# Reordering a cross-attention pipeline: dependents pulled apart on VectorE, a small product moved there from GpSimd, GpSimd's passes turned round, one normalisation a step later, transposes inside projections

## The chip, the core and the metric

The program runs on one core of a Trainium2 chip. TensorE multiplies into PSUM, VectorE and ScalarE read PSUM and SBUF, GpSimd reads and writes SBUF alone, SyncE issues the transfers. The metric is the device time of one execution in microseconds (us).

## The reference

Four sequences of 2048 rows of 512 (`x`) attend to 77 rows of 384 each (`ctx_768`):

```
Q = layer_norm(x @ W_text + b_text) * g1 + beta1
V = ctx @ W_audio + b_audio
K = layer_norm(V) * g2 + beta2
alpha = softmax(Q @ K.T / sqrt(512))
out = layer_norm((alpha @ V) @ W_out + b_out + x) * g_out + beta_out
```

## The kernel before

The weights are folded first, up to about 48 us: after that one projection of `x` gives the scores, the squared norm and the mean that the first layer norm needs, and `V @ W_out` is one small matrix for each sequence. Everything is fp32, split into a rounded part (`hi`) and a rest (`lo`).

The rows are then worked through in 32 steps of 256 rows, two tiles (t = 0, 1) of 128 rows in each. The work of a step is spread over the engines and over some six steps: in the pass b of its `body` an engine works on the newest tiles (lag 0) and on tiles that are 1 to 6 steps older. The order on each engine is written out by hand. Semaphores tie the engines together, and nothing reorders the instructions at run time. VectorE, ScalarE and GpSimd have their steps unrolled; TensorE and SyncE loop. The stages of a step, with the names that the rows show:

- TensorE transposes `xs` into `psT`, the one bank for this (lag 0, `transpose_x`); ScalarE rounds it to `x_hi` (`hi_part`), VectorE takes the rest `x_lo` (`lo_part`). Only then may the next transposes overwrite `psT`.
- TensorE projects into `psY` (lag 1, `project`): 8 matmuls on `x_hi`, 2 and then 4 on `x_lo`. VectorE adds up the scores in two parts (`part_of_scores` writes `sc_part`, `scores_and_quad` writes `sc`, which lies in the rows of `xs`, and then the quadratic form into `stat`, as `waste_dve`).
- VectorE prepares `stat_eps` (`guard`), GpSimd takes it to the power -1/2 (`rstd`): four columns, two for the first layer norm of lag 2, two for the last one of lag 4.
- VectorE makes `logits` and `neg_max` (lag 2, `shifted_logits`), ScalarE exponentiates (`exponentials`) and rounds into `parts` (`prob_round`), VectorE takes the rest (`prob_rest`) and `inv_sum`. TensorE transposes `parts` into `psE`, in the middle of the second projection.
- TensorE multiplies the probabilities with the values (lag 3, `mix`, into `psO`, the one bank for this), VectorE adds the residual (`residual`, `hid`), ScalarE squares with a sum (`square`).
- `shift2` is the pair of products mean times `rstd`, for both tiles of lag 4: 128x2 elements. ScalarE normalises with it (`normalise`, `zs`), GpSimd multiplies by `gain` (`gain_of`) and adds `shift` (`shift_of`), a pass of 128x512 each. SyncE stores tiles of lag 6.

Each `body` names the order. On GpSimd it is now: `rstd`, `shift2`, gain and shift of tile 1 of lag 5, gain and shift of tile 0 of lag 4. After the loop the last steps stand written out by hand, with tiles on their own (`last_logits`, `score_guard`, `sums_of` and others on VectorE; `inverse_root`, `mean_shift`, `late_gain`, `late_shift` on GpSimd).

Of the kernel before, what the change touches and what calls it, by code (L numbers as in the profile page):

```python
# [25 lines left out]
ALU = mybir.AluOpType  # L26
ACT = mybir.ActivationFunctionType
# [6 lines left out]
def cross_attention(nc, x, ctx, w_text, b_text, w_audio, b_audio, w_out, b_out,  # L34
# [8 lines left out]
    T = 2  # L43
# [20 lines left out]
    with ExitStack() as stack:  # L64
# [321 lines left out]
        def _(pool):  # L386
# [79 lines left out]
            def body(b, i, live):  # L466

                if live(2) or live(4):
                    wait_if_positive(pool, stat_ready, 1, i, b - 1)
                    nc.gpsimd.tensor_tensor(rstd[:, b, :], stat_eps[:, b, :], neg_half[:], ALU.pow).then_inc(rstd_ready, 1)  # L470
                if live(4):
                    q = (b - 4) % B
                    wait_if_positive(pool, rstd_ready, 1, i, b - 1)
                    nc.gpsimd.tensor_tensor(shift2[:, q, :], sc[:, q, :, NX], rstd[:, b, T:2 * T], ALU.mult).then_inc(shift2_ready, 1)
                if live(5):
                    gain_of(b, i, 1, 5)
                    shift_of(b, i, 1, 5)
                if live(4):
                    gain_of(b, i, 0, 4)
                    shift_of(b, i, 0, 4)  # L480

# [3 lines left out]
            def inverse_root(n, q, at, w):  # L485
                pool.wait_ge(stat_ready, n)
                nc.gpsimd.tensor_tensor(rstd[:, q, at:at + w], stat_eps[:, q, at:at + w], neg_half[:, 0:w], ALU.pow).then_inc(rstd_ready, 1)

            def mean_shift(n, j):
                pool.wait_ge(rstd_ready, n)  # L490
                nc.gpsimd.tensor_tensor(shift2[:, j % B, :], sc[:, j % B, :, NX], rstd[:, j % B, T:2 * T], ALU.mult).then_inc(shift2_ready, 1)

# [8 lines left out]
            inverse_root(STEPS - 1, (LAST + 1) % B, 0, 2 * T)  # L501
            mean_shift(STEPS - 1, LAST - 3)
            late_gain(LAST - 4, 1)
# [3 lines left out]
            inverse_root(STEPS + 1, (LAST + 2) % B, 1, 2 * T - 1)  # L507
            mean_shift(STEPS + 1, LAST - 2)
            late_shift(LAST - 3, 0)
# [10 lines left out]
        def _(act):  # L520
# [132 lines left out]

            def normalise(b, i, t):

                q = (b - 4) % B
                wait_if_positive(act, shift2_ready, 1, i, b - 3)
                stored = i + (b - 4) // B
                if t == 0 and (not isinstance(stored, int) or stored > 0):
                    act.wait_ge(out_stored[q], 16 * stored)  # L660
                nc.scalar.activation(zs[:, q, t, :], hid[:, b % 2, t, :], ACT.Identity,  # L661
                                     bias=shift2[:, q, t:t + 1], scale=rstd[:, b, T + t:T + t + 1]).then_inc(z_ready, 1)

# [22 lines left out]
            def body(b, i, live):  # L686
                if live(0):
                    hi_part(b, i, 0)
                if live(3):
                    square(b, i, 0)  # L690
                if live(4):
                    normalise(b, i, 0)
                if live(2):
                    exponentials(b, i)
                    prob_round(b, i)
                if live(0):
                    hi_part(b, i, 1)
                if live(2):
                    parts_out(b, i)
                if live(3):  # L700
                    square(b, i, 1)
                if live(4):
                    normalise(b, i, 1)

# [38 lines left out]

            params(GAIN_P, gain, x_lo_ready, T * STEPS, gain_p_ready)
            square(0, END, 0)
            normalise(0, END, 0)
# [24 lines left out]
        def _(dve):  # L771
# [198 lines left out]
            def residual(b, i, t):  # L970
# [6 lines left out]
                                               xs[:, q, t, :], ALU.mult, ALU.add).then_inc(hid_ready, 1)  # L977

            def shifted_logits(b, i):
                q = (b - 2) % B  # L980
                wait_if_positive(dve, rstd_ready, 1, i, b - 1)
                wait_if_positive(dve, sc_ready, T, i, T * (b - 2) + T)
                wait_if_positive(dve, prob_ready, T, i, T * (b - 4) + T)
                for t in range(T):
                    nc.vector.scalar_tensor_tensor(logits[:, b % 2, t, :], sc[:, q, t, 1:1 + S], rstd[:, b, t:t + 1],  # L985
                                                   score_d[:, q, :], ALU.mult, ALU.add).then_inc(logits_ready, 1)
                wait_if_positive(dve, logits_ready, T, i, T * (b - 2) + T)
                nc.vector.reduce_max(neg_max[:, q, :], logits[:, b % 2, :, :], axis=AX_X, negate=True).then_inc(max_ready, 1)  # L988
# [12 lines left out]
            def body(b, i, live):  # L1001
                if live(2):
                    scores_and_quad(b - 1, i, 1)
                if live(2) or live(4):
                    guard(b, i, live)
                if live(3):
                    residual(b, i, 0)
                if live(0):
                    lo_part(b, i, 0)
                if live(2):  # L1010
                    shifted_logits(b, i)
                if live(1):
                    part_of_scores(b, i, 0)
                    scores_and_quad(b, i, 0)
                if live(2):
                    prob_rest(b, i)
                if live(3):
                    residual(b, i, 1)
                if live(0):
                    lo_part(b, i, 1)  # L1020
                if live(2):
                    inverse_sum(b, i)
                if live(1):
                    part_of_scores(b, i, 1)

# [69 lines left out]
            shifted_logits(0, END)  # L1095
            part_of_scores(0, END, 0)
            scores_and_quad(0, END, 0)
            prob_rest(0, END)
            score_guard(0, 1, T * LAST + 1)
# [6 lines left out]
            gained(LAST - 2, 1)  # L1106
            last_rest(0)
            last_logits(1)
            scaled(LAST - 2, 1, STEPS + 1, 1)
# [16 lines left out]
        def _(pe):  # L1126
# [179 lines left out]

            def project(b, i, t, between=None):

# [8 lines left out]
                for n in range(2 * KD):  # L1317
                    k, right = n // 2, n % 2
                    if first and k == KD - 1 and right == 0:
                        pe.wait_ge(m_lo, KD)  # L1320
                    to = B_AT + right * HALF
                    nc.tensor.matmul(psY[:, t, to:to + HALF], x_hi[:, par, t, k * P:(k + 1) * P],  # L1322
# [26 lines left out]
            def body(b, i, live):  # L1349
                if isinstance(i, int) and (i, b) == (0, 2):  # L1350
                    constant(1, D_BANK)
                if live(0):
                    transpose_x(b, i, 0)
                if live(3):
                    mix(b, i, 0, 3)
                if live(1):
                    project(b, i, 0)
                if live(3):
                    mix(b, i, 1, 3)
                if live(0):  # L1360
                    transpose_x(b, i, 1)
                if live(1):
                    project(b, i, 1, transpose_prob if live(2) else None)

# [67 lines left out]
```

## Time and profile before

| | us |
|---|---|
| three runs | 271.63, 271.93, 275.46 (median 271.93) |
| the profiled execution | 271.35 |
| its span, first to last instruction | 269.6 |

Busy time in the span: TensorE 257.3 us (95%), VectorE 238.0 (88%), GpSimd 209.3 (78%), ScalarE 202.1 (75%). The mean granted TensorE clock is 0.993. Between 80 and 240 us, where all stages run, a stretch of 10 us holds 10.0 us of TensorE, 9.4 to 9.5 of VectorE, 9.6 to 9.7 of GpSimd and 8.1 to 8.8 of ScalarE: four engines that are nearly full say little about which wait ends last, so the order within a step has to be read.

### The profile page before, as it was taken

The numbers are of one execution on the slowest core, as the hardware profiler recorded it, in microseconds if no ns is written. First come the engines' busy times: TensorE is split into PE (matmuls) and PEld (weight loads), VectorE is DVE, ScalarE is ACT, GpSimd is POOL, SyncE is SP. The second block draws the span as 40 slices with busy tenths as digits, with TensorE's granted clock in tenths as the row PEclk, the third lists the DMA queues.
The fourth block names the chain that finished last, engine by engine and source line by source line (L and its number), as shares of the span: only waits on it lengthen the run. The fifth ranks groups of instructions, "written<-read, shape, count | busy, mean of one in ns | idle before, by whom it ended". The sixth has DMA issues, their size and how long they took to land.

```text
span 269.6 us, 5946 instructions
## 1 busy us (share of the span) xinstructions
PE 257.3 (95%) x1667; PEld 232.3 (86%) x1667; DVE 238.0 (88%) x719; ACT 202.1 (75%) x516; POOL 209.3 (78%) x232
## 2 busy tenths in 40 slices
PE   7899999999999999999999999999999999999970
PEld 6678868899999999999999999989999999999830
DVE  3858479879999999999999999899999999999894
ACT  3775267246788888888888888888888888888981
POOL 6075630011599999999999999999999999999985
PEclk9999999999999999999999999999999999999997
DMA  6905199332225445444454444544444444444217
GB/s 203 317 30 186 42 340 347 108 126 91 79 77 189 163 175 172 165 160 163 158 163 169 168 163 153 161 156 156 157 157 157 156 156 156 156 158 168 94 49 272
DMA packets 19456, 43.25 MB, mean 160 GB/s; under 512 B 2050, under 2 KB 2382, under 8 KB 19434
## 3 DMA queue, kind: packets, MB, share of 16 engines
q1 hardware_dynamic: 18810, 41.96, 46.0%
q10 hardware_dynamic: 624, 1.06, 1.2%
q14 instruction: 16, 0.13, 0.2%
q8 instruction: 6, 0.10, 0.1%
HBM read 21.19 MB, written 16.78 MB: 141 GB/s over the span
## 4 chain that ended last, share of the span: by engine, by line
DVE 63%; PE 14%; issue 10%; POOL 5%; ACT 2%; DMA 2%; SPq 1%; DVEq 0%; POOLq 0%; ACTq 0%
DVE x_lo L854 13%; DVE hid L976 13%; DVE waste_dve L956 12%; DVE xs L954 5%; DVE logits L985 5%; DVE neg_max L988 3%; DVE sc_part L946 3%; DMA zs<-in_ctx_dram 2%; DVE parts L998 2%; PE psY L1145 2%; PE psT L1220 1%; DVE stat L956 1%; PE psY L1220 1%; PE psT L1170 1%; POOL zs L464 1%
## 5 line engine op out<-in xcount | busy, mean ns | idle before, releaser
L1322 PE MATMUL psY<-proj,x_hi 128*128 128x336 f32 x512 | 92.4, 322 | 0.0
L1322 PEld LDWEIGHTS psY<-proj,x_hi 128*128 128x128 f32 x512 | 80.8, 188 | 2.8
L464 POOL TENSOR_TENSOR zs<-zs,shift 128x512 f32<-128x512 f32 x55 | 71.0, 1291 | 4.3
L458 POOL TENSOR_TENSOR zs<-zs,gain 128x512 f32<-128x512 f32 x55 | 70.9, 1289 | 1.0 <-ACT zs L661 1.0
L470 POOL TENSOR_TENSOR rstd<-stat_eps,neg_half 128x4 f32<-128x4 f32 x30 | 30.5, 1017 | 32.2 <-DVE stat_eps L968 32.2
L1333 PE MATMUL psY<-proj,x_lo 128*128 128x336 f32 (+1 forms) x256 | 50.5, 319 | 0.0
L956 DVE CUSTOM_DVE_ANT_0 waste_dve<-psY,xs,sums 128x515 bf16<-128x515 f32 x64 | 48.4, 757 | 2.2
L650 ACT ACTIVATE waste_act<-hid,xs 128x512 bf16<-128x512 f32 x60 | 43.0, 717 | 8.6 <-DVE hid L976 8.6
L661 ACT ACTIVATE zs<-hid,shift,rstd 128x512 f32<-128x512 f32 x59 | 47.5, 805 | 0.0
L976 DVE SCALAR_TENSOR_TENSOR hid<-psO,inv_sum,xs 128x512 f32<-128x512 f32 x60 | 44.8, 746 | 0.1
L854 DVE TENSOR_TENSOR x_lo<-psT,x_hi 128x512 fp32r<-128x512 f32 x64 | 43.5, 680 | 0.7 <-ACT x_hi L619 0.5
L619 ACT ACTIVATE x_hi<-psT 128x512 fp32r<-128x512 f32 x64 | 37.6, 588 | 5.7 <-PE psT L1253 5.7
L1253 PE MATMUL psT<-ident,xs 128*128 128x128 f32 x256 | 40.1, 279 | 0.4
L1333 PEld LDWEIGHTS psY<-proj,x_lo 128*128 128x128 f32 x256 | 39.0, 189 | 0.0
L1253 PEld LDWEIGHTS psT<-ident,xs 128*128 128x128 f32 x256 | 29.5, 140 | 10.6 <-DVE x_lo L854 5.0
L684 ACT ACTIVATE parts_t<-psE 128x512 fp32r<-128x512 f32 x31 | 18.6, 599 | 22.5 <-PE psE L1304 22.5
L1345 PE MATMUL psO<-wo_hi,parts_t 128*128 128x512 f32 x60 | 26.7, 445 | 0.1
L1345 PE MATMUL psO<-wo_lo,parts_t 103*128 103x512 f32 x60 | 23.7, 394 | 0.0
L1326 PEld LDWEIGHTS psY<-proj,x_lo 128*128 128x128 f32 x128 | 22.1, 188 | 0.0
L954 DVE TENSOR_TENSOR xs<-psY,sc_part 128x79 f32<-128x79 f32 x64 | 15.4, 240 | 7.5 <-PE psY L1333 0.7
L1326 PE MATMUL psY<-proj,x_lo 128*128 128x256 f32 (+1 forms) x128 | 21.7, 251 | 0.0
L670 ACT ACTIVATE psD<-logits,neg_max 128x77 f32<-128x77 f32 x62 | 19.1, 309 | 2.3 <-DVE neg_max L988 2.3
(264 smaller groups left out, 418.3 us busy)
## 6 DMA issues: line engine op xcount, KB each, us to landing
xs<-in_x_dram SPq DMA_DIRECT2D x64, 256.0 KB, 3.0
out_dram<-zs SPq DMA_DIRECT2D x29, 512.0 KB, 3.9
proj<-proj SPq DMA_DIRECT2D x4, 768.0 KB, 8.5
out_dram<-zs SPq DMA_DIRECT2D x6, 256.0 KB, 2.1
xs<-in_L_xattn_W_text_dram SPq DMA_DIRECT2D x4, 256.0 KB, 3.6
xs<-in_L_xattn_W_out_dram SPq DMA_DIRECT2D x2, 512.0 KB, 4.3
wa<-in_L_xattn_W_audio_dram SPq DMA_DIRECT2D x1, 768.0 KB, 6.3
zs<-in_ctx_dram SPq DMA_DIRECT2D x1, 462.0 KB
```

What stands on the lines that cost most here:

```text
L458: nc.gpsimd.tensor_tensor(zs[:, q, t, :], zs[:, q, t, :], gain[:], ALU.mult).then_inc(zg_ready, 1)
L464: nc.gpsimd.tensor_tensor(zs[:, q, t, :], zs[:, q, t, :], shift[:], ALU.add).then_inc(out_ready, 1)
L650: nc.scalar.activation(waste_act[:, t, :], hid[:, (b - 3) % 2, t, :], ACT.Square, bias=sc[:, q, t, NX:NX + 1], accum_out=stat[:, (b + 1) % ...
L661: nc.scalar.activation(zs[:, q, t, :], hid[:, b % 2, t, :], ACT.Identity, bias=shift2[:, q, t:t + 1], scale=rstd[:, b, T + t:T + t + 1]).t ...
L854: nc.vector.tensor_tensor(x_lo[:, b % 2, t, :], psT[:], f32(x_hi[:, b % 2, t, :]), ALU.subtract).then_inc(x_lo_ready, 1)
L956: nc.vector.tensor_tensor_reduce(out=waste_dve[:, t, 0:QUAD_W], in0=psY[:, t, QUAD_AT:QUAD_AT + QUAD_W], in1=xs_rows[:, q, t, X_AT - 1:X_A ...
L976: nc.vector.scalar_tensor_tensor(hid[:, (b - 3) % 2, t, :], psO[:], inv_sum[:, q, t:t + 1], xs[:, q, t, :], ALU.mult, ALU.add).then_inc(hi ...
L1253: last = nc.tensor.transpose(psT[:, k * P:(k + 1) * P], xs[:, b, t, k * P:(k + 1) * P], ident[:])
L1322: nc.tensor.matmul(psY[:, t, to:to + HALF], x_hi[:, par, t, k * P:(k + 1) * P], proj[:, q, k, right * HALF:(right + 1) * HALF], start=(k = ...
L1326: last = nc.tensor.matmul(psY[:, t, B_AT + SW + k * P:512], x_lo[:, par, t, k * P:(k + 1) * P], proj[:, q, k, SW + k * P:HALF], start=Fals ...
L1333: last = nc.tensor.matmul(psY[:, t, 512 + skip:512 + HALF], x_lo[:, par, t, k * P:(k + 1) * P], proj[:, q, k, HALF + skip:ROW_W], start=Fa ...
L1345: last = nc.tensor.matmul(psO[:], parts_t[0:rows, (b - lag) % 2, t, n, :], v[0:rows, q, :], start=(n == 0), stop=(n == 1))
```

## The change

- VectorE: the row maximum (`largest`) is taken out of `shifted_logits` and stands after the first `part_of_scores`; `inverse_sum` moves ahead of `prob_rest`; the second `part_of_scores` moves ahead of the second `lo_part`. `mean_shift`, the product that makes `shift2`, moves from GpSimd to VectorE, after the first `scores_and_quad`.
- GpSimd: without `shift2`; the order is `rstd`, shift of tile 0 of lag 5, gain and shift of tile 1 of lag 5, gain of tile 0 of lag 4. Shift of tile 0 so comes a step later.
- ScalarE: tile 1 is normalised a step later (lag 5), right after the first `hi_part`; tile 0 is normalised after the second `hi_part`, behind the exponentials.
- TensorE: the transposes of tile 0 and the first `mix` stand inside the first projection, after 2 of its matmuls; the transposes of tile 1 inside the second one, after 3.
- The written-out ends follow. There ScalarE keeps `normalise(0, END, 0)` ahead of `exponentials(0, END)`.

```diff
 # GpSimd, body
-                if live(4):
-                    q = (b - 4) % B
-                    wait_if_positive(pool, rstd_ready, 1, i, b - 1)
-                    nc.gpsimd.tensor_tensor(shift2[:, q, :], sc[:, q, :, NX], rstd[:, b, T:2 * T], ALU.mult).then_inc(shift2_ready, 1)
                 if live(5):
+                    shift_of(b, i, 0, 5)
                     gain_of(b, i, 1, 5)
                     shift_of(b, i, 1, 5)
                 if live(4):
                     gain_of(b, i, 0, 4)
-                    shift_of(b, i, 0, 4)
 # GpSimd, the end
             inverse_root(STEPS - 1, (LAST + 1) % B, 0, 2 * T)
-            mean_shift(STEPS - 1, LAST - 3)
+            late_shift(LAST - 4, 0)
             late_gain(LAST - 4, 1)
...
             inverse_root(STEPS + 1, (LAST + 2) % B, 1, 2 * T - 1)
-            mean_shift(STEPS + 1, LAST - 2)
             late_shift(LAST - 3, 0)
 # ScalarE, body
                     hi_part(b, i, 0)
+                if live(5):
+                    normalise(b, i, 1, 5)
                 if live(3):
                     square(b, i, 0)
-                if live(4):
-                    normalise(b, i, 0)
...
                     hi_part(b, i, 1)
+                if live(4):
+                    normalise(b, i, 0)
...
-                if live(4):
-                    normalise(b, i, 1)
 # ScalarE, the end
+            normalise(0, END, 1, 5)
             square(0, END, 0)
             normalise(0, END, 0)
             exponentials(0, END)
 # VectorE
+            def mean_shift(n, j):
+                dve.wait_ge(rstd_ready, n)
+                nc.vector.tensor_tensor(shift2[:, j % B, :], sc[:, j % B, :, NX], rstd[:, j % B, T:2 * T], ALU.mult).then_inc(shift2_ready, 1)
...
                     part_of_scores(b, i, 0)
+                if live(2):
+                    largest(b, i)
+                if live(1):
                     scores_and_quad(b, i, 0)
+                if live(4):
+                    mean_shift(B * i + b - 1, B * i + b - 4)
                 if live(2):
+                    inverse_sum(b, i)
                     prob_rest(b, i)
                 if live(3):
                     residual(b, i, 1)
+                if live(1):
+                    part_of_scores(b, i, 1)
                 if live(0):
                     lo_part(b, i, 1)
-                if live(2):
-                    inverse_sum(b, i)
-                if live(1):
-                    part_of_scores(b, i, 1)
 # VectorE, the end
             part_of_scores(0, END, 0)
+            largest(0, END)
             scores_and_quad(0, END, 0)
+            mean_shift(STEPS - 1, LAST - 3)
             prob_rest(0, END)
...
             last_rest(0)
+            mean_shift(STEPS + 1, LAST - 2)
             last_logits(1)
 # TensorE
-                if live(0):
-                    transpose_x(b, i, 0)
-                if live(3):
-                    mix(b, i, 0, 3)
+                def fill(t):
+                    transpose_x(b, i, t)
+                    if t == 0 and live(3):
+                        mix(b, i, 0, 3)
                 if live(1):
-                    project(b, i, 0)
+                    project(b, i, 0, within=lambda: fill(0), at=2)
                 if live(3):
                     mix(b, i, 1, 3)
-                if live(0):
-                    transpose_x(b, i, 1)
                 if live(1):
-                    project(b, i, 1, transpose_prob if live(2) else None)
+                    project(b, i, 1, transpose_prob if live(2) else None, within=lambda: fill(1), at=3)
```

## Rows read from the trace of the kernel before

**Rows 1.** One line by source: VectorE's `guard`, once a step; shortest, median, longest.
```profile
L968 DVE SCALAR_TENSOR_TENSOR stat_eps<-stat,psD x31: 157/159/161, 55.2 to 250.1; 128x4 f32<-128x4 f32 x31
```

**Rows 2.** Timeline of VectorE over one step: start, duration, engine, line, operation, out<-in.
```profile
152.19 0.16 DVE L968 SCALAR_TENSOR_TENSOR stat_eps<-stat,psD 128x4 f32<-128x4 f32 x1
152.30 0.75 DVE L976 SCALAR_TENSOR_TENSOR hid<-psO,inv_sum,xs 128x512 f32<-128x512 f32 x1
...
153.57 0.49 DVE L985 SCALAR_TENSOR_TENSOR logits<-xs,rstd,psD 128x77 f32<-128x77 f32 x2
154.09 0.32 DVE L988 TENSOR_REDUCE neg_max<-logits 128x2 f32<-128x154 f32 x1
154.32 0.23 DVE L946 TENSOR_TENSOR sc_part<-psY,score_c 128x79 f32<-128x79 f32 x1
154.66 0.24 DVE L954 TENSOR_TENSOR xs<-psY,sc_part 128x79 f32<-128x79 f32 x1
154.93 0.76 DVE L956 CUSTOM_DVE_ANT_0 waste_dve<-psY,xs,sums 128x515 bf16<-128x515 f32 x1
...
155.66 0.26 DVE L997 TENSOR_TENSOR parts<-psD,parts 128x102 fp32r<-128x102 f32 x1
...
156.62 0.68 DVE L854 TENSOR_TENSOR x_lo<-psT,x_hi 128x512 fp32r<-128x512 f32 x1
...
157.61 0.24 DVE L954 TENSOR_TENSOR xs<-psY,sc_part 128x79 f32<-128x79 f32 x1
...
158.69 0.16 DVE L968 SCALAR_TENSOR_TENSOR stat_eps<-stat,psD 128x4 f32<-128x4 f32 x1
```

**Rows 3.** Timeline of ScalarE in the same step.
```profile
153.09 0.72 ACT L650 ACTIVATE waste_act<-hid,xs 128x512 bf16<-128x512 f32 x1 [0.23 <-DVE hid L976]
...
153.81 0.80 ACT L661 ACTIVATE zs<-hid,shift,rstd 128x512 f32<-128x512 f32 x1
154.52 0.31 ACT L670 ACTIVATE psD<-logits,neg_max 128x77 f32<-128x77 f32 x1
```

**Rows 4.** Timeline of GpSimd in the same step.
```profile
152.43 1.02 POOL L470 TENSOR_TENSOR rstd<-stat_eps,neg_half 128x4 f32<-128x4 f32 x1
153.53 0.19 POOL L474 TENSOR_TENSOR shift<-xs,rstd 128x2 f32<-128x2 f32 x1
153.67 1.29 POOL L458 TENSOR_TENSOR zs<-zs,gain 128x512 f32<-128x512 f32 x1
```

**Rows 5.** Timeline of TensorE where the next step begins.
```profile
157.35 0.66 PE L1253 MATMUL psT<-ident,xs 128*128 128x128 f32 x4
...
158.08 0.39 PE L1345 MATMUL psO<-wo_lo,parts_t 103*128 103x512 f32 x1
```

**Rows 6.** Timelines at the end: `sums_of` on VectorE twice, and a GpSimd pass.
```profile
256.68 0.15 DVE L1073 TENSOR_TENSOR mean_sum<-xs,prob_sum 128x2 f32<-128x2 f32 x1
...
259.98 0.46 DVE L1073 TENSOR_TENSOR mean_sum<-xs,prob_sum 128x2 f32<-128x2 f32 x1
```
```profile
259.16 1.26 POOL L495 TENSOR_TENSOR zs<-zs,gain 128x512 f32<-128x512 f32 x1
```

**Rows 7.** Timelines of the end, VectorE and GpSimd.
```profile
250.05 0.16 DVE L968 SCALAR_TENSOR_TENSOR stat_eps<-stat,psD 128x4 f32<-128x4 f32 x1
...
253.51 0.26 DVE L997 TENSOR_TENSOR parts<-psD,parts 128x102 fp32r<-128x102 f32 x1
...
254.72 0.29 DVE L1081 SCALAR_TENSOR_TENSOR logits<-xs,rstd,psD 128x77 f32<-128x77 f32 x1
...
257.85 0.28 DVE L1081 SCALAR_TENSOR_TENSOR logits<-xs,rstd,psD 128x77 f32<-128x77 f32 x1
```
```profile
257.92 1.28 POOL L499 TENSOR_TENSOR zs<-zs,shift 128x512 f32<-128x512 f32 x1
```

**Rows 8.** Timelines while weights are folded: VectorE and GpSimd start almost together.
```profile
18.12 0.68 DVE L830 CUSTOM_DVE_ANT_0 waste_dve<-xs,bt_rows 128x512 bf16<-128x512 f32 x1
```
```profile
18.14 1.79 POOL L418 TENSOR_TENSOR wo_lo<-xs,wo_hi 128x512 fp32r<-128x512 f32 x1
```

More of the change, by code:

```diff
@@ L487, in inverse_root @@
                 nc.gpsimd.tensor_tensor(rstd[:, q, at:at + w], stat_eps[:, q, at:at + w], neg_half[:, 0:w], ALU.pow).then_inc(rstd_ready, 1)
-            def mean_shift(n, j):
-                pool.wait_ge(rstd_ready, n)
-                nc.gpsimd.tensor_tensor(shift2[:, j % B, :], sc[:, j % B, :, NX], rstd[:, j % B, T:2 * T], ALU.mult).then_inc(shift2_ready, 1)
             def late_gain(j, t):
@@ L652, in square, with normalise @@
                                      accum_out=stat[:, (b + 1) % B, T + t:T + t + 1]).then_inc(sq_ready, 1)
[L654 to L658, printed above, removed]
+            def normalise(b, i, t, lag=4):
+                q = (b - lag) % B
+                wait_if_positive(act, shift2_ready, 1, i, b - lag + 1)
+                stored = i + (b - lag) // B
                 if t == 0 and (not isinstance(stored, int) or stored > 0):
                     act.wait_ge(out_stored[q], 16 * stored)
-                nc.scalar.activation(zs[:, q, t, :], hid[:, b % 2, t, :], ACT.Identity,
-                                     bias=shift2[:, q, t:t + 1], scale=rstd[:, b, T + t:T + t + 1]).then_inc(z_ready, 1)
+                nc.scalar.activation(zs[:, q, t, :], hid[:, q % 2, t, :], ACT.Identity,
+                                     bias=shift2[:, q, t:t + 1], scale=rstd[:, q, T + t:T + t + 1]).then_inc(z_ready, 1)
             def exponentials(b, i):
@@ L986, in shifted_logits, with largest @@
                                                    score_d[:, q, :], ALU.mult, ALU.add).then_inc(logits_ready, 1)
+            def largest(b, i):
+                q = (b - 2) % B
                 wait_if_positive(dve, logits_ready, T, i, T * (b - 2) + T)
@@ L1305, in transpose_prob, with project @@
                 last.then_inc(probT_psum, 1)
-            def project(b, i, t, between=None):
+            def project(b, i, t, between=None, within=None, at=None):
                 q, par = (b - 1) % B, (b - 1) % 2
@@ L1320, in project @@
                         pe.wait_ge(m_lo, KD)
+                    if n == at:
+                        within()
                     to = B_AT + right * HALF
```

## The prediction

> **What bounds the kernel now.** The first view is the group of one instruction that comes once a step: `stat_eps` comes 31 times from 55.2 to 250.1 us, 6.50 us a step [rows 1], and 30 such steps are 195 of the 269.6 us. The second is the timeline of VectorE over one step, 152.19 to 158.69 [rows 2], read for the gaps. Where the next instruction doesn't need the one before it, it starts 0.08 to 0.09 us before that one's recorded end (`neg_max` 154.09 + 0.32, then 154.32); where it does, 0.03 to 0.11 us after it (`sc_part` 154.32 + 0.23, then `xs` 154.66). VectorE has hardly another pause. The third view is ScalarE's timeline: the square waits for `hid`, the normalisation of tile 0 follows, and only then come the exponentials, at 154.52 [rows 3], which hold `parts` at 155.66 [rows 2]. So the step is a ring: `hid`, square, normalisation, exponentials, `parts`, the rest of VectorE's step, `stat_eps`, `hid`. GpSimd is as full: `rstd` begins 0.24 after `stat_eps`, and four passes of 1.29, `rstd` 1.02 and the slot of `shift2` (153.45 to 153.67) fill 6.4 to 6.5 us [rows 4].
>
> **VectorE's dependents.** Two gaps after `sc_part` (0.11 each becomes an overlap of 0.08) and the one ahead of `neg_max` (0.03 becomes 0.08) are worth 0.19 + 0.19 + 0.11 = 0.49 us of VectorE's own time [rows 2]. The moved instructions keep their durations.
>
> **ScalarE.** Without the normalisation between square and exponentials (153.81 to 154.52 [rows 3]) the exponentials follow `neg_max` alone. The order is then no part of the ring; normalising tile 1 a step on costs nothing while ScalarE is busy some 8.5 of 10 us.
>
> **TensorE.** No matmul is added or removed. The transposes no longer open a step by waiting for `x_lo` (156.62 + 0.68 = 157.30, transposes 157.35 [rows 2, 5]); two matmuls go first. But `mix` of tile 0 stays behind them, and `hid` behind `mix`: its second matmul begins 0.73 after the transposes and lands 0.39 later [rows 5], 1.20 after `x_lo` ended with the wake-ups. This makes a ring of its own: 1.20; `hid` to `logits` 1.27; the `logits` pair 0.41 and `sc_part` 0.15 without the gap; `neg_max` to the exponentials 0.35 (0.32 and a wake-up); exponentials to `parts` 1.14; `parts` to `x_lo` 0.96 with `sc_part` 0.15 between; `x_lo` 0.68 [rows 2, 3]. The sum is 6.31 us: what the step would be if nothing else held it, 0.19 under the present one. Bounds from both sides are 6.25 (the transposes' start hidden) and 6.40 (two of the overlaps absent).
>
> **The shift pair.** As an instruction it is small: 0.15 us, 0.07 from start to start. It frees 0.22 us on GpSimd [rows 4], and the turned order another 0.1. What decides is where its operands lie. The means lie in the rows of `xs`, `rstd` in SBUF too: two SBUF inputs. Every VectorE instruction of the present step takes at most one tensor from SBUF (the other is `psY`, `psT`, `psO` or `psD` [rows 2]). After the loop `mean_sum` has the very form of the pair, 128x2 from `xs` and another SBUF tile: it took 0.15 at 256.68, with GpSimd idle, and 0.46 at 259.98, inside a GpSimd pass that ran from 259.16 to 260.42 [rows 6]. It ended 0.02 after that pass; less its own 0.15 it began 0.13 before the pass's end. The trace shows the same twice more (21.68 and 262.26), each time to that 0.13. So I take it that the pair stands still until the GpSimd pass in progress is all but over, and VectorE, which is in order, with it.
>
> The Trainium skill, "SBUF — State Buffer", section "Who interferes with whom", says that a VectorE instruction with two SBUF inputs contends with a GpSimd instruction that reads SBUF, as they share a read port. The trace agrees: 0.46 against 0.15 us [rows 6].
>
> Where does the pair fall? Count from `stat_eps`. `rstd` at 0.24; shift of tile 0 0.99 later (1.02 less an overlap of 0.03); gain of tile 1 1.24 after that (a pass to the next, 257.92 to 259.16 [rows 6, 7]), so from 2.47 to 3.76, with the port free at 3.63. VectorE: `hid` 0.11, `neg_max` 1.83 later (1.27 + 0.41 + 0.15), `xs` 0.23, quadratic form 0.27, and 0.68 of that: the pair is due at 3.12, always in that gain pass, since `stat_eps` starts both. It is held for 0.5 us. From 3.63: pair 0.08, `inv_sum` 0.07, `parts` to `x_lo` 0.96 + 0.15, `x_lo` to `xs` 0.60, `xs` to `stat_eps` 1.08 [rows 2] make **6.57**, in place of 6.50 now. Unrounded starts would put it 0.02 to 0.03 lower, so 6.55, with 6.48 and 6.62 as bounds. What the other edits free is spent as waiting: VectorE has 0.5 us less to do and stands still for 0.5.
>
> **The ends.** In the written-out end ScalarE keeps the normalisation of tile 0 ahead of the exponentials, and this now needs the pair, which is held. Pair done at 250.05 + 3.63 + 0.15 = 253.83, normalisation at 253.87, exponentials 0.71 later, `parts` 1.14 later: 255.72 where it was 253.51 [rows 3, 7], and the next tile's `logits` (254.72) fall behind by about 2.1, GpSimd's `rstd` for it likewise. The second pair waits for an `rstd` behind which GpSimd at once starts a pass of 1.28 (a place that `shift2` held so far, the pass began at 257.92 [rows 7]); held to its end, it delays the `logits` of 257.85 by another 1.0, of which some 0.1 is slack there and 0.3 comes back, as `mean_sum` no longer meets a pass [rows 6]. Together +2.7, between +1.5 (first pair not held) and +3.5. At the start GpSimd is empty, the first two or three steps gain 0.1 each: -0.3.
>
> **The sum.** 27 steps with all stages by +0.05 make +1.4; -0.3; +2.7: +3.8 us. The profiled execution of 271.35 becomes 275.1; the median of the runs shown lies 0.6 higher, so **275.7**, 1.4% more. Two per cent, about what a measurement of this kernel tells from no change, is 5.4 us: under 266.5 is faster, over 277.4 slower.
>
> **Rivals.** *The pair is not held*, 2 elements being read between a pass's reads. Then the ring through `mix` stands, 6.31: 29 steps by -0.19 are -5.5, hitches of VectorE that stay give back 0.4, the end costs 1.5: 271.93 - 3.6 = 268.3. For it speaks only that GpSimd's pauses are not shown in such a place; against it are three held instructions of three [rows 6]. Chance 0.12. *The pair loses the port again*: GpSimd's shift of tile 1 is next, 0.08 after gain; if that goes first, the pair stands for 1.37 more in each step, 27 by 1.4 above the forecast: 313. It decides as soon as GpSimd takes the port ahead of a waiting VectorE. Against it: at 18.12 VectorE began as one pass was ending, kept its 0.68, and GpSimd's next pass, begun at 18.14, took 1.79 in place of 1.29 [rows 4, 8]. Chance 0.05. *Pulling apart buys nothing*: the overlaps in `x_lo` and behind fall away, the step is 6.64: 278. Chance 0.04; the starts of rows 2 speak against it.
>
> The Trainium skill has that last one as a rule: "VectorE: DVE Perf Modes", section "The DRAIN you can't avoid", holds that a semaphore between chained VectorE operations costs nothing extra. The rows differ: -0.09 without a dependence against +0.11 with one [rows 2].
>
> **How the numbers follow.** The forecast has 0.74; its own range is 271.5 to 279 (steps of 6.48 to 6.62 and the end's bounds, not all at once). The remaining 0.05 lies between the first rival and it, with a hold shorter than 0.5. The range that holds 8 in 10 reaches down to the first rival: 268.0 to 279.0. Faster by over 2% needs steps under 6.31 and no loss at the end: 0.03. Slower by over 2%: the second and third rival and the top of the forecast, 0.20. Same: 0.77.
>
> **What the profile would show.** Right: the line of `mean_shift` on VectorE with a mean of some 0.6 us in the steps, ending just behind a gain pass of GpSimd, `stat_eps` 6.5 to 6.6 apart, exponentials right behind `neg_max`, GpSimd waiting some 0.2 us for `stat_eps` in each step, and the end 2 to 3 us longer than 19.6 us after the last `stat_eps`. Wrong: `mean_shift` at 0.15 and steps of 6.3, with `hid` waiting for `mix`. What would break the forecast is a shift in phase between GpSimd and VectorE, so that the pair meets another pass or none.

## The result, and the profile after

| | before | after |
|---|---|---|
| median of 20 runs each | 272.22 us | 274.81 us (274.12 to 278.12) |
| ratio | | 1.0112, 95% interval 1.0087 to 1.0137 |

The change makes the kernel 1.1% slower, about 3 us; the forecast was 275.7, 1.4%. The ratio is taken from the fast runs alone, so it isn't the quotient of the two medians, which is 1.0095.

The profiled execution of after took 278.12, with a span of 276.4; it is a long one, as its first `stat_eps` comes 2.8 us later than in the profile of before, 58.0 against 55.2 [rows 1]. In the other profiles below that point lies anywhere between 54.4 and 57.6. The run with ScalarE's end in another order has the code of after up to the end, and there it comes at 55.9, so those 2.8 us belong to that execution and not to the change. From there on the two can be compared. First the lines of `stat_eps` and of the pair by source (shortest, median, longest in ns, first and last start in us):

```profile
L960 DVE SCALAR_TENSOR_TENSOR stat_eps<-stat,psD x31: 157/159/161, 58.0 to 253.6; 128x4 f32<-128x4 f32 x31
L973 DVE TENSOR_TENSOR shift<-xs,rstd x30: 153/552/1112, 73.7 to 264.0; 128x2 f32<-128x2 f32 x30
```

Thirty steps take 195.65 us where they took 194.85 (253.63 - 57.98 and 250.05 - 55.20, starts to the hundredth), 0.8 more. The first two, in which not all stages run, take 6.20 and 6.32; one, in which TensorE stood 0.48 us waiting for a load of `xs`, is a hitch of 7.00; the others lie at 6.51 to 6.56. A pair alone takes 0.15, the median here is 0.55. The timelines of one step, VectorE, then GpSimd, ScalarE and TensorE (start, duration, engine, line, operation):

```profile
155.78 0.16 DVE L960 SCALAR_TENSOR_TENSOR stat_eps<-stat,psD 128x4 f32<-128x4 f32 x1
156.02 0.75 DVE L968 SCALAR_TENSOR_TENSOR hid<-psO,inv_sum,xs 128x512 f32<-128x512 f32 x1
...
157.84 0.30 DVE L987 TENSOR_REDUCE neg_max<-logits 128x2 f32<-128x154 f32 x1
...
159.00 0.55 DVE L973 TENSOR_TENSOR shift<-xs,rstd 128x2 f32<-128x2 f32 x1
...
162.29 0.16 DVE L960 SCALAR_TENSOR_TENSOR stat_eps<-stat,psD 128x4 f32<-128x4 f32 x1
```
```profile
158.25 1.29 POOL L458 TENSOR_TENSOR zs<-zs,gain 128x512 f32<-128x512 f32 x1
159.62 1.29 POOL L464 TENSOR_TENSOR zs<-zs,shift 128x512 f32<-128x512 f32 x1
```
```profile
158.18 0.33 ACT L661 ACTIVATE psD<-logits,neg_max 128x77 f32<-128x77 f32 x1 [0.56 <-DVE neg_max L987]
```
```profile
155.58 0.40 PE L1353 MATMUL psO<-wo_lo,parts_t 103*128 103x512 f32 x1
```

Read VectorE's rows and GpSimd's side by side. The pair is due at 159.00, 3.22 us after `stat_eps`, while GpSimd's gain pass runs from 158.25 to 159.54; it ends at 159.55. GpSimd's next pass starts only at 159.62. The exponentials follow `neg_max` and have idled 0.56 before it, so ScalarE's order is out of the ring, and still the step is no shorter: 162.29 - 155.78 = 6.51. `hid` starts 0.24 after `stat_eps` where it started at 0.11 [rows 2], as the second matmul of `mix` ends only at 155.98. So VectorE waits for the `mix` here too, but that only brings it later to a pair that is held to the same instant.

Two of the thirty pairs fall where no pass is in progress, and these two are not held. One of them comes in the step with the hitch (VectorE, then GpSimd):

```profile
106.93 0.16 DVE L973 TENSOR_TENSOR shift<-xs,rstd 128x2 f32<-128x2 f32 x1
```
```profile
105.59 1.30 POOL L458 TENSOR_TENSOR zs<-zs,gain 128x512 f32<-128x512 f32 x1
```

The pass ends at 106.89, the pair starts 0.04 later and takes 0.16. The other, at 73.71, takes 0.15. The 28 that start inside a pass all end 0.01 to 0.03 after that pass.

The end, from the last `stat_eps` to the end of the span, is 276.4 - 253.6 = 22.8 us; before it was 269.6 - 250.1 = 19.5 [rows 7]. VectorE, GpSimd, ScalarE and TensorE there:

```profile
256.65 0.76 DVE L973 TENSOR_TENSOR shift<-xs,rstd 128x2 f32<-128x2 f32 x1
259.31 0.27 DVE L996 TENSOR_TENSOR parts<-psD,parts 128x102 fp32r<-128x102 f32 x1 [1.90 <-ACT parts L669]
...
260.43 0.29 DVE L1084 SCALAR_TENSOR_TENSOR logits<-xs,rstd,psD 128x77 f32<-128x77 f32 x1
...
261.72 0.24 DVE L946 TENSOR_TENSOR xs<-psY,sc_part 128x79 f32<-128x79 f32 x1 [0.58 <-PE psY L1341]
...
264.04 1.11 DVE L973 TENSOR_TENSOR shift<-xs,rstd 128x2 f32<-128x2 f32 x1
265.07 0.28 DVE L1084 SCALAR_TENSOR_TENSOR logits<-xs,rstd,psD 128x77 f32<-128x77 f32 x1
```
```profile
256.11 1.28 POOL L487 TENSOR_TENSOR zs<-zs,gain 128x512 f32<-128x512 f32 x1
...
263.85 1.28 POOL L491 TENSOR_TENSOR zs<-zs,shift 128x512 f32<-128x512 f32 x1
```
```profile
257.44 0.81 ACT L652 ACTIVATE zs<-hid,shift,rstd 128x512 f32<-128x512 f32 x1 [2.10 <-DVE shift L973]
258.16 0.31 ACT L661 ACTIVATE psD<-logits,neg_max 128x77 f32<-128x77 f32 x1
```
```profile
259.75 0.33 PE L1309 MATMUL psE<-ident,parts 128*128 128x128 f32 x1 [2.45 <-DVE parts L997]
```

Each pair ends 0.02 after the pass that it met (256.65 + 0.76 and 256.11 + 1.28; 264.04 + 1.11 and 263.85 + 1.28). The first keeps the normalisation and, behind it, the exponentials waiting. The first of the last tiles' `logits` start 6.8 after the last `stat_eps` (before 4.67), those of the second 11.4 (before 7.80) [rows 7].

### The profile page after: what moved, and what is told of

Its sections match the earlier page's. It is cut to its first block, busy times and chain, and to the rows that moved or that the text cites. A ratio compares the mean times of both kernels' runs of the same rounds, so it can differ in the third digit from the quotient of the medians.

```text
span 276.4 us, 5946 instructions
## 1 busy us (share of the span) xinstructions
PE 261.6 (95%) x1667; PEld 236.3 (86%) x1667; DVE 243.2 (88%) x749; ACT 207.7 (75%) x516; POOL 203.6 (74%) x202
## 4 chain that ended last, share of the span: by engine, by line
PE 79%; DVE 8%; DMA 5%; ACT 2%; issue 2%; POOL 2%; SPq 1%; POOLq 0%; ACTq 0%; DVEq 0%
PE psY L1330 25%; PE psY L1341 12%; PE psT L1259 10%; PE psO L1353 9%; PE psE L1309 4%; PE psY L1334 4%; DMA zs<-in_ctx_dram 3%; PE psE L1310 2%; DMA xs<-in_x_dram 2%; PE psY L1151 2%; PE psT L1176 1%; DVE waste_dve L948 1%; PE psT L1226 1%; PE psY L1226 1%; PE psY L1176 1%
## 5 line engine op out<-in xcount | busy, mean ns | idle before, releaser
L1330 PE MATMUL psY<-proj,x_hi 128*128 128x336 f32 x512 | 103.1, 324 | 0.0
L1330 PEld LDWEIGHTS psY<-proj,x_hi 128*128 128x128 f32 x512 | 82.8, 189 | 5.6 <-issue 0.4
L464 POOL TENSOR_TENSOR zs<-zs,shift 128x512 f32<-128x512 f32 x54 | 69.7, 1291 | 2.1
L661 ACT ACTIVATE psD<-logits,neg_max 128x77 f32<-128x77 f32 x62 | 19.8, 319 | 17.7 <-DVE neg_max L987 17.7
L1309 PE MATMUL psE<-ident,parts 128*128 128x128 f32 x62 | 17.0, 301 | 2.7 <-DVE parts L997 2.6
```

The costliest lines, as they stand in the source:

```text
L464: nc.gpsimd.tensor_tensor(zs[:, q, t, :], zs[:, q, t, :], shift[:], ALU.add).then_inc(out_ready, 1)
```

## Experiments

The theory: the pair is held until GpSimd's pass is all but over, VectorE with it, and without that the ring through the first `mix` would give steps of 6.31. The rivals: TensorE's new order makes the 6.52 by itself; pulling dependents apart buys nothing; the end is longer for another reason. Four runs take the hold away in different ways or mend the end, the next three undo one edit each, and the last three are the best version, one edit alone on the kernel before, and one step beyond.

**The pair without a second SBUF tensor.**

```diff
-nc.vector.tensor_tensor(shift2[:, j % B, :], sc[:, j % B, :, NX], rstd[:, j % B, T:2 * T], ALU.mult).then_inc(shift2_ready, 1)
+for t in range(T):
+    last = nc.vector.tensor_scalar(shift2[:, j % B, t:t + 1], sc[:, j % B, t, NX:NX + 1],
+                                   rstd[:, j % B, T + t:T + t + 1], None, ALU.mult)
+last.then_inc(shift2_ready, 1)
```

> The changed kernel (274.8 us, steps of 6.52) with the shift pair on VectorE in the same place, but as two instructions of one element per row, the inverse root as a per-row scalar operand: no instruction has a second SBUF tensor any more. Theory (the pair stands still until GpSimd's gain pass is all but over, and that hold is what fills the step): each of the two takes about 0.1 us, the steps fall to the ring through the first mix, 6.31 to 6.36, so 27 by -0.18 are -4.9, and the end loses the two holds, -1.6; about 268.3 us, 1.4% under the kernel before. Rival 1 (TensorE's new order makes the 6.52 by itself, the hold is idle time that would be there anyway): steps stay at 6.50 to 6.53 and only the end gains, about 273. Rival 2 (pulling dependents apart on VectorE buys nothing, so VectorE's own work is the step): two instructions are longer than one without its hold, steps of 6.45 to 6.5, about 272.

268.67 us, 0.9895 of before (0.9861 to 0.9930). By source, a pair inside a gain pass, and the place where the ring closes (VectorE, GpSimd, VectorE, TensorE):

```profile
L960 DVE SCALAR_TENSOR_TENSOR stat_eps<-stat,psD x31: 157/158/160, 55.4 to 245.7; 128x4 f32<-128x4 f32 x31
L974 DVE TENSOR_SCALAR shift<-xs,rstd x60: 201/206/211, 71.1 to 255.3; 128x1 f32<-128x1 f32 x60
```
```profile
153.83 0.33 DVE L974 TENSOR_SCALAR shift<-xs,rstd 128x1 f32<-128x1 f32 x2
```
```profile
153.14 1.31 POOL L458 TENSOR_TENSOR zs<-zs,gain 128x512 f32<-128x512 f32 x1
```
```profile
155.26 0.68 DVE L846 TENSOR_TENSOR x_lo<-psT,x_hi 128x512 fp32r<-128x512 f32 x1
...
156.98 0.16 DVE L960 SCALAR_TENSOR_TENSOR stat_eps<-stat,psD 128x4 f32<-128x4 f32 x1
157.16 0.75 DVE L968 SCALAR_TENSOR_TENSOR hid<-psO,inv_sum,xs 128x512 f32<-128x512 f32 x1
```
```profile
156.03 0.62 PE L1262 MATMUL psT<-ident,xs 128*128 128x128 f32 x4
...
156.73 0.40 PE L1356 MATMUL psO<-wo_lo,parts_t 103*128 103x512 f32 x1
```

All sixty instructions take 0.20 to 0.21 us, GpSimd's passes beside them or not, a pair 0.33 in all, and the step is (245.7 - 55.4) / 30 = 6.34. `x_lo` ends at 155.94, transposes and `mix` follow, and `hid` starts 0.18 after `stat_eps` where it used to start at 0.11: the forecast's ring, 1.22 from the end of `x_lo` to `hid` where 1.20 was forecast. TensorE's order is not the 6.52, and pulling apart is worth something. One instruction more a step, and the kernel is some 2% faster than after. The end is 266.9 - 245.7 = 21.2, still 1.7 longer than before.

**The pair back on GpSimd**, the rest as in the change.

```diff
 # GpSimd, body (and the same in the end), behind rstd
...
+    nc.gpsimd.tensor_tensor(shift2[:, q, :], sc[:, q, :, NX], rstd[:, b, T:2 * T], ALU.mult).then_inc(shift2_ready, 1)
 # VectorE (and the same in the end)
...
-    mean_shift(B * i + b - 1, B * i + b - 4)
```

> The changed kernel with the shift pair back on GpSimd, right behind the inverse root, in the steps and in the end; every other edit stays. Theory (hold): VectorE has no wait left in the step, the ring is 6.31, but GpSimd's own work (1.02 + 0.22 + four passes of 1.25 with its wait) is 6.35 to 6.4, so steps of 6.35 to 6.42: 27 by -0.13 are -3.5, the end -2; about 269.3 us. Rival 1 (TensorE's order makes 6.52): steps unchanged, about 273. Rival 2 (pulling apart buys nothing): steps of 6.48 to 6.52, about 272.5.

269.55 us, 0.9906 (0.9863 to 0.9949); steps of 6.36. No pair is held anywhere, and yet the end is 269.5 - 248.5 = 21.0 us, 1.5 more than before. GpSimd and VectorE there:

```profile
250.18 1.29 POOL L499 TENSOR_TENSOR zs<-zs,shift 128x512 f32<-128x512 f32 x1
...
254.03 0.55 POOL L487 TENSOR_TENSOR rstd<-stat_eps,neg_half 128x1 f32<-128x1 f32 x1
```
```profile
254.62 0.29 DVE L1088 SCALAR_TENSOR_TENSOR logits<-xs,rstd,psD 128x77 f32<-128x77 f32 x1 [1.39 <-POOL rstd L487]
```

The pass at 250.18 is the shift of tile 0 that the turned order leaves over; a gain and a shift pass follow it. It stands ahead of the inverse root for the last tile, and the `logits` wait 1.39 for that.

**The pair earlier in the step**, still with two SBUF inputs.

```diff
                     largest(b, i)
+                if live(4):
+                    mean_shift(B * i + b - 1, B * i + b - 4)
                 if live(1):
                     scores_and_quad(b, i, 0)
-                if live(4):
-                    mean_shift(B * i + b - 1, B * i + b - 4)
```

> The changed kernel with the shift pair moved up on VectorE, from behind the first scores_and_quad to right behind the row maximum; still one instruction with two SBUF inputs. It is then due 2.2 to 2.3 us after stat_eps, as GpSimd's first pass (shift of tile 0) ends at 2.4 to 2.5. Theory (it is held to 0.13 us before the end of whatever pass is in progress): its mean in the steps falls from 0.55 to 0.2 to 0.3 us, the hold of some 0.15 lies in the ring, steps of 6.33 to 6.42, about 270.5 us with the end unchanged. If the hold were a fixed cost of an instruction with two SBUF inputs in this place (not tied to a pass's end), it stays 0.55 and so do the steps, 274.8. Rival 1 (TensorE's order): the pair gets shorter, the steps stay at 6.52, about 274.8.

271.12 us, 0.9960 (0.9930 to 0.9990); steps of (247.2 - 55.6) / 30 = 6.39 with one hitch of 7.47, most at 6.32 to 6.40; median of the pair 0.31. VectorE and GpSimd:

```profile
154.19 0.33 DVE L973 TENSOR_TENSOR shift<-xs,rstd 128x2 f32<-128x2 f32 x1
```
```profile
153.20 1.30 POOL L464 TENSOR_TENSOR zs<-zs,shift 128x512 f32<-128x512 f32 x1
```

Now it meets the shift pass, ends 0.02 after that one's end, and waits 0.18. The hold is no fixed price of the instruction; it is what is left of the pass. The end, unmended, is still 23.0 us.

**ScalarE's end in the order of its steps.**

```diff
             square(0, END, 0)
-            normalise(0, END, 0)
             exponentials(0, END)
             prob_round(0, END)
+            normalise(0, END, 0)
```

> The changed kernel, with one edit in ScalarE's written-out end alone: exponentials and rounding of the last step stand ahead of the normalisation of tile 0, as they do in the steps. Theory (this normalisation waits for the held shift pair and delays the exponentials): from the last stat_eps to the end of the span it falls from 22.8 us by 1.5 to 2.1, steps unchanged at 6.52; about 273.0 us. Rival (the end is longer because of the second pair, or because GpSimd's work of a step late is still to be done): the end falls by less than 0.7, about 274.5.

274.09 us, 1.0089 (1.0013 to 1.0166), too wide an interval to tell from after. In the profile the end falls as said, to 272.2 - 251.0 = 21.2, by 1.6, the steps stay at 6.50. What stops it there (VectorE):

```profile
256.69 0.29 DVE L1084 SCALAR_TENSOR_TENSOR logits<-xs,rstd,psD 128x77 f32<-128x77 f32 x1 [0.88 <-POOL rstd L483]
```

The exponentials no longer wait, but the left-over pass of GpSimd stands behind them as the next to be late: 0.88 of idle time. The first of these `logits` start 5.69 after `stat_eps` in place of 6.80, 1.1 earlier, the second (260.85) 9.85 in place of 11.44. The further 0.5 between them is the wait of 0.58 for TensorE in the profile of after, which this profile doesn't have; the edit itself is worth 1.1.

**TensorE's order undone**, first with the pair held, then with it split.

```diff
+                if live(0):
+                    fill(0)
                 if live(1):
-                    project(b, i, 0, within=lambda: fill(0), at=2)
+                    project(b, i, 0)
...
+                if live(0):
+                    fill(1)
                 if live(1):
-                    project(b, i, 1, transpose_prob if live(2) else None, within=lambda: fill(1), at=3)
+                    project(b, i, 1, transpose_prob if live(2) else None)
```

> The changed kernel with TensorE's order of before: transposes of tile 0 and the first mix ahead of the first projection, transposes of tile 1 ahead of the second; everything else, the held pair too, stays. Theory (the hold on VectorE makes the 6.52, and TensorE's interleaving is hidden behind it): steps of 6.50 to 6.56, about 275 us. Rival (the interleaving is what keeps the step from being longer still, since two matmuls now cover the wake-up after x_lo): steps of 6.6 to 6.7, 277 to 280.

> The version with the pair as two instructions of one SBUF input (268.7 us, steps of 6.34, hid waiting for the first mix), with TensorE's order of before as well. Theory (the ring x_lo, transposes, mix, hid is the same in both orders, as the mix stays behind the transposes, and TensorE's weight loads fill only 6.05 us of a step): steps of 6.31 to 6.40, 268 to 270.5 us. Rival (without the hold the transposes inside the projections are worth something): steps of 6.45 to 6.55, 272 to 275.

277.16 us, 1.0192 (1.0156 to 1.0229), and 271.50, 0.9987 (0.9948 to 1.0026). Here the theory missed. With the hold, steps alternate between 6.52 and 6.68, a mean of 6.58; without it they are 6.44, between the two expectations and nearer to the rival. So the interleaving gives 0.06 to 0.10 a step, 2.4 to 2.8 us in all (difference of the medians). Why, in VectorE's and TensorE's timelines of the second:

```profile
156.00 0.68 DVE L846 TENSOR_TENSOR x_lo<-psT,x_hi 128x512 fp32r<-128x512 f32 x1
156.82 0.24 DVE L946 TENSOR_TENSOR xs<-psY,sc_part 128x79 f32<-128x79 f32 x1
```
```profile
155.98 0.80 PE L1344 MATMUL psY<-proj,x_lo 128*128 128x336 f32 x4
```

`xs` starts 0.14 after `x_lo` ended, where it starts 0.03 before that end with the new order (155.91 against 155.94): it waits for the projection of tile 1, whose last matmul ends at 156.78. In the old order TensorE stands at the transposes until `x_lo` is there, and the projections behind them are late. That is 0.17 more; 0.07 come back, as `hid` starts 0.11 after `stat_eps` again and not 0.18.

**VectorE's chained pairs put back**, on the version with the pair split (the `if live` lines are left out).

```diff
                     shifted_logits(b, i)
+                    largest(b, i)
                     part_of_scores(b, i, 0)
-                    largest(b, i)
                     scores_and_quad(b, i, 0)
...
-                    part_of_scores(b, i, 1)
                     lo_part(b, i, 1)
+                    part_of_scores(b, i, 1)
```

> The version with the pair as two instructions of one SBUF input (268.7 us, steps of 6.34), with VectorE's three chained pairs put back: the row maximum right behind the logits, and each first part of the scores right ahead of its second part. No instruction is added. Theory (a dependent instruction starts 0.03 to 0.11 us after the end of the one it needs, an independent one 0.08 before): 0.49 us a step, of which some 0.05 is slack now, so steps of 6.75 to 6.8 and about 281 us. Rival (a semaphore between chained VectorE operations costs nothing extra): steps and time unchanged, 268.7.

277.57 us, 1.0213 (1.0167 to 1.0258); steps of (254.3 - 54.4) / 30 = 6.66, so +0.32 and 9 us where 0.41 to 0.46 and 12 were expected. VectorE's stretch from `logits` to `xs`:

```profile
155.48 0.49 DVE L984 SCALAR_TENSOR_TENSOR logits<-xs,rstd,psD 128x77 f32<-128x77 f32 x2
156.01 0.32 DVE L990 TENSOR_REDUCE neg_max<-logits 128x2 f32<-128x154 f32 x1
156.24 0.23 DVE L938 TENSOR_TENSOR sc_part<-psY,score_c 128x79 f32<-128x79 f32 x1
156.57 0.24 DVE L946 TENSOR_TENSOR xs<-psY,sc_part 128x79 f32<-128x79 f32 x1
```

It is 1.09 us from start to start; in the version that it comes from, the same four instructions take 0.77 (152.11 to 152.88). The second place, `hid` to `xs`, takes 1.60 against 1.45. Together 0.47 us, of 0.49 forecast; two thirds of it reach the step. Most of the rest fills a wait that is there anyway: in the version with the pair split `hid` starts about 0.2 after `stat_eps`, held by the `mix`, here 0.11.

**The end mended**, on the version with the pair split: ScalarE as above, and

```diff
 # GpSimd, the end
+            inverse_root(STEPS, (LAST + 2) % B, 0, 1)
             late_shift(LAST - 4, 1)
-            inverse_root(STEPS, (LAST + 2) % B, 0, 1)
 # VectorE, the end
-            mean_shift(STEPS + 1, LAST - 2)
             last_logits(1)
+            mean_shift(STEPS + 1, LAST - 2)
```

> The pair as two instructions of one SBUF input, and the written-out end mended in three places: exponentials ahead of the normalisation of tile 0 on ScalarE, GpSimd's inverse root for the last tile one pass earlier, the second pair behind the last logits. Theory: steps of 6.34 as in the version with the pair split; the end, 21.2 us after the last stat_eps there and 19.55 in the kernel before, loses 0.7 by the order on ScalarE and 0.9 by the pass that no longer stands ahead of the inverse root: 19.5 to 20.0; about 267.2 us. Rival (the end is longer since one more pass of 1.25 us of GpSimd is left over for it, whatever the order): 20.8 to 21.2, about 268.5.

268.59 us, 0.9892 (0.9839 to 0.9946). `stat_eps` by source, and one row of VectorE's timeline in the end:

```profile
L960 DVE SCALAR_TENSOR_TENSOR stat_eps<-stat,psD x31: 157/158/160, 54.9 to 245.7; 128x4 f32<-128x4 f32 x31
```
```profile
250.16 0.29 DVE L1087 SCALAR_TENSOR_TENSOR logits<-xs,rstd,psD 128x77 f32<-128x77 f32 x1
```

In the profile the theory holds: steps of (245.7 - 54.9) / 30 = 6.36, with one of 6.85, the end is 265.5 - 245.7 = 19.8, the first of the last `logits` start 4.47 after `stat_eps`, earlier than in the kernel before, and that execution took 267.25. The median is the rival's 268.5: the six runs spread over 3.9 us, and a gain of 1.4 over the version with the pair split stays unresolved. Both beat the kernel before by 1.1%, and neither is shown to be the better.

**VectorE's order alone, on the kernel before.** The edit is the VectorE part of the change, without `mean_shift`.

> The kernel before with one part of the change alone: VectorE's order (row maximum behind the first part of the scores, the inverse sum ahead of the rest of the probabilities, the second part of the scores ahead of x_lo). The pair stays on GpSimd, and GpSimd, ScalarE and TensorE keep their order. Theory (several rings lie close together: GpSimd with the pair and its old order at 6.45 to 6.48, TensorE's old order at 6.44): the 0.47 us freed on VectorE turn into waiting, steps of 6.44 to 6.49, 270.5 to 272 us. Rival (VectorE alone sets the step of the kernel before): steps of 6.1 to 6.3, 260 to 266 us.

271.83 us, 0.9978 (0.9936 to 1.0021), steps of (251.0 - 56.2) / 30 = 6.49: no change. The time freed turns up as waiting:

```profile
ACT parts_t L684 <- PE psE L1310: 21.6, 25, 1.0
DVE parts L1000 <- ACT parts L678: 3.9, 23, 0.2
```

That is from the view of waits from 80 to 240 us (us in all, times, longest); the second is not in that of before, and the first has grown by 3.8. Between 200 and 212 us VectorE stands about 0.25 ahead of `parts`, 0.1 to 0.2 ahead of the second `xs` and 0.1 ahead of the first `x_lo` in each step. GpSimd isn't in the view: it has its pair and its old order and never waits. Its timeline from one `rstd` to the next:

```profile
199.24 1.02 POOL L470 TENSOR_TENSOR rstd<-stat_eps,neg_half 128x4 f32<-128x4 f32 x1
...
204.48 1.29 POOL L464 TENSOR_TENSOR zs<-zs,shift 128x512 f32<-128x512 f32 x1
205.73 1.01 POOL L470 TENSOR_TENSOR rstd<-stat_eps,neg_half 128x4 f32<-128x4 f32 x1
```

`rstd` starts 0.04 before the recorded end of the pass ahead of it, and 205.73 - 199.24 = 6.49: GpSimd's own six instructions fill the step, so no order of VectorE's can shorten it.

**The first `mix` ahead of the transposes**, on the version with the end mended.

```diff
                 def fill(t):
-                    transpose_x(b, i, t)
                     if t == 0 and live(3):
                         mix(b, i, 0, 3)
+                    transpose_x(b, i, t)
```

> The version with the pair split and the end mended (268.6 us, steps of 6.34), with one more edit: inside the first projection the first mix stands ahead of the transposes, not behind them. Theory (in that version hid waits 0.07 us for a mix that waits for transposes that wait for x_lo): the ring through x_lo is cut, VectorE's own work of 6.25 to 6.28 sets the step; 28 steps by -0.07 are -2, about 266.6 us. Rival (the transposes come 0.5 us later, and x_hi and x_lo behind them, so that VectorE waits for x_hi instead): steps of 6.34 to 6.6, 268.6 to 275.

269.62 us, 0.9857 (0.9788 to 0.9926), an interval that takes in that of the version it comes from almost whole; the steps tell more, (249.3 - 57.4) / 30 = 6.40: the rival. VectorE and ScalarE:

```profile
153.25 0.75 DVE L968 SCALAR_TENSOR_TENSOR hid<-psO,inv_sum,xs 128x512 f32<-128x512 f32 x1
154.08 0.69 DVE L846 TENSOR_TENSOR x_lo<-psT,x_hi 128x512 fp32r<-128x512 f32 x1
```
```profile
153.45 0.60 ACT L610 ACTIVATE x_hi<-psT 128x512 fp32r<-128x512 f32 x1 [0.65 <-PE psT L1262]
```

`hid` follows `stat_eps` at once again, but `x_hi` waits 0.65 for the transposes, and `x_lo` starts 0.08 after `hid` ended in place of 0.08 before.

## Why the prediction came out right

**What bounds the kernel.** Right in that GpSimd is as full as the ring. The run with VectorE's order alone shows how much hangs on it: 0.47 us freed on VectorE change nothing while GpSimd's own work takes 6.49. In the kernel before GpSimd waits once between 80 and 240 us, for 0.3. With the pair gone from it and the order turned, it waits 0.37 in each step of after. TensorE's old order alone holds the step at 6.44. Steps below 6.4 appear only with VectorE's and TensorE's edits both in and the hold gone or short (0.18 with the pair earlier).

**VectorE's dependents.** Forecast 0.49 us a step, measured 0.47 in two stretches, of which 0.32 reach the step when nothing hides it. The rival that pulling apart buys nothing has fallen. The Trainium skill, "VectorE: DVE Perf Modes", section "The DRAIN you can't avoid", says of eight copies in a row that a semaphore after each costs nothing extra. The run with the chained pairs put back is another case: the instructions are the same, but three in each step wait for the one right ahead of them, and the kernel is 9 us slower.

**ScalarE.** Right: the exponentials wait for `neg_max` alone, with 0.56 us to spare.

**TensorE's ring.** 6.31 was forecast for a step that nothing else holds; with the pair split the mean is 6.34, and many of the later steps are at 6.31 to 6.33. What the forecast passed over is the second effect of the interleaving: the projection of tile 1 comes earlier, worth 0.06 to 0.10 us a step. The prediction gave TensorE's edit only the ring through `mix`; the sum did not need it, but whoever had undone that edit as useless would have lost 2.4 us or more.

**The shift pair.** This is the step that decides, and it held as put: due in the gain pass, freed at the pass's end, done 3.77 after `stat_eps` (forecast 3.78), and what VectorE had gained was stood away. It was held for 0.40 (0.55 less 0.15) and not 0.5, as the wait for the `mix` made VectorE 0.10 later; the step is none the longer for that. The 28 pairs that met a pass were held and the two that met none were not, so the rival without a hold has fallen. Three runs take the hold off in three ways and each gives the steps back: no second SBUF tensor, 6.34; the pair on GpSimd, 6.36; the pair where the pass is nearly over, 6.39 with a hitch of 1.1 us in one step. The Trainium skill, "SBUF — State Buffer", section "Who interferes with whom", has both sides: an instruction with two SBUF inputs contends with a GpSimd instruction that reads SBUF, one with at most one (outside the modes with two ports) does not. The trace agrees: a median of 0.55 us with two, and with one tensor input and a per-row scalar 0.20 to 0.21, all sixty times. That the pair loses the port again (313 us) is excluded: the longest of thirty took 1.11 us, less than one pass.

**The sum.** Steps: 6.52 and not 6.55, and the first two 0.06 shorter together in place of 0.3; all thirty make +0.8, for +1.4 - 0.3 = +1.1. End: +3.2 in the profile, for +2.7, inside its bounds. That makes 4.0 against 3.8 in the profile, while the timed ratio stands for 3.05; that the forecast lies so near is in part that its errors cancel.

**The end.** In the profile of after its terms came as forecast. The first of the last `logits` are 6.80 - 4.67 = 2.1 late (forecast 2.1), the second pair takes 1.0 over its 0.15 (forecast 1.0), and `mean_sum` no longer meets a pass (0.15 at 267.07). The 0.5 above the sum is the wait for TensorE at its lower clock. The run with TensorE's order undone has the same end without that: 276.1 - 253.9 = 22.2, 2.7 more than before.

What the prediction missed stands behind these terms and shows only when they are mended. The turned order leaves GpSimd one pass more, and with the pair back on GpSimd, so with none held, the end is 1.5 longer. That is why the exponentials first give back 1.1 and not 2.1. Nor is the hold the larger part there: with the pair split the end is still 1.7 longer, as the normalisation ahead of the exponentials waits for a pair that VectorE reaches 3.0 us after `stat_eps`. With three mends at once the end is back at 19.8; how much GpSimd's alone would bring isn't shown.

## What to carry to other kernels

Before an operation moves to another engine, look at where its operands lie and at what the neighbour is doing at that moment: 128x2 elements cost 0.55 us in each step here, and the same product written as two instructions with a per-row scalar costs 0.33 and turns a loss of 1.1% into a gain of 1.1%. Where several engines are nearly full, one edit may show nothing alone; undo each one on the version from which the worst wait has gone. Work that is moved a step on comes back in the written-out end, ahead of something.

## What the runs showed of the hardware

The hold costs GpSimd nothing: its next pass starts 159.62 - 159.54 = 0.08 after the one before, as it does with the pair split (153.14 + 1.31, then 154.53). VectorE's waiting instruction is through in that gap (it ends at 159.55).

In the end of after, TensorE had nothing to do for 2.45 us while it waited for the late `parts`, and from about 260 the granted clock stood at the lower level, 1.2 GHz (0.50 in each us from 260 to 263), until about 263.5. Busy time, granted clock (PEclk, third from the end) by stretches of 2 us:

```profile
259.60:261.60 2.00, 1.85 (x9) 1.85 (x10) 1.49 (x6) 1.56 (x4) 1.76 (x2) 0.60 0.64 262
261.60:263.60 2.00, 2.00 (x5) 0.93 (x5) 1.81 (x7) 1.19 (x5) 0.62 (x2) 0.54 0.00 0
```

Four matmuls that take 0.80 us in the steps took 1.36, and VectorE's `xs` waited 0.58 for them: a wait that one engine passes on can so cost twice. With the exponentials first, that place shows a clock of 1.00 and no such wait. But the idle time alone doesn't decide it. The run with TensorE's order undone and the pair held has the same wait:

```profile
259.98 0.33 PE L1309 MATMUL psE<-ident,parts 128*128 128x128 f32 x1 [2.45 <-DVE parts L997]
```

There the clock stays at 1.00, the four matmuls take 0.81 (260.39), and `xs` starts at 261.47 without that wait. In the profile with the pair earlier in the step the clock falls again, behind 2.44 us. What makes the difference stays open. Whether the timed runs of after had this drop isn't known, as each kernel has one profile.
